# The experts' silu written as a tanh from the exponential's table set and a second product

**Profile.** How to read it: one execution, slowest core, us unless ns; L and a number is a source line. 1 busy time by engine, 2 the same in 40 slices (tenths; PEclk the granted TensorE clock), 3 DMA queues, 4 the chain that set the end, 5 groups by cost and what they waited for, 6 DMA issues and landing times. The chain is left out here.

```text
span 1177.2 us, 14533 instructions
## 1 busy us (share of the span) xinstructions
PE 861.5 (73%) x4024; PEld 563.0 (48%) x4024; DVE 799.6 (68%) x1741; ACT 637.7 (54%) x1007; POOL 710.9 (60%) x619
## 2 busy tenths in 40 slices
PE   4286786855788998778789977668868798725364
PEld 2032332421346766534557653345767788513254
DVE  5478979886867867677877787995635554656501
ACT  1467374572388889549668864244625364313331
POOL 3697878769866557987847587756106631443133
PEclk9698797986889999888889988678979799756577
DMA  9545434336434666745446555332666465100020
GB/s 283 113 123 127 125 105 123 98 98 178 115 112 119 202 185 192 214 119 149 118 137 177 150 172 184 94 94 81 203 203 200 135 173 168 54 24 12 20 69 27
DMA packets 135377, 155.26 MB, mean 132 GB/s; under 512 B 16070, under 2 KB 85823, under 8 KB 135169
## 3 DMA queue, kind: packets, MB, share of 16 engines
q1 hardware_dynamic: 128208, 138.83, 41.5%
q0 software_dynamic: 7088, 15.51, 4.1%
HBM read 134.35 MB, written 23.25 MB: 134 GB/s over the span
## 5 line engine op out<-in xcount | busy, mean ns | idle before, releaser
L559 POOL TENSOR_TENSOR ring<-chan,ring 128x512 f32<-128x512 f32 x256 | 322.8, 1279 | 167.8 <-DVE ps L1178 89.6
L917 PE MATMUL ps<-ring,consts_s 128*128 128x512 f32 x512 | 299.2, 716 | 83.1 <-POOL ring L567 82.9
L668 ACT ACT_TABLE_LOAD x175 | 224.5, 1283 | 57.4 <-PE ps L957 16.6
L707 ACT ACTIVATE ps<-chan,neg_a 128x512 f32<-128x512 f32 x256 | 175.7, 690 | 135.0 <-DVE ring L1186 66.4
L939 PE MATMUL ps<-xgT,w_s 128*112 128x128 f32 x1104 | 202.8, 310 | 49.1 <-DVE act_s L1305 25.4
L917 PEld LDWEIGHTS ps<-ring,consts_s 128*128 128x128 f32 x512 | 108.6, 228 | 214.3 <-POOL ring L567 110.7
L939 PEld LDWEIGHTS ps<-xgT,w_s 128*112 128x112 f32 x1104 | 168.1, 191 | 73.6 <-issue 31.5
L567 POOL TENSOR_TENSOR ring<-ring 128x512 f32<-128x512 f32 x128 | 164.7, 1287 | 0.4
L940 PE MATMUL ps<-sel,bias_s 72*112 72x128 bf16 x552 | 127.7, 231 | 0.0
L1178 DVE TENSOR_TENSOR_SCAN ring<-ps,carry,ring 128x512 f32<-128x512 f32 x64 | 81.9, 1280 | 65.1 <-ACT ps L707 35.9
L1178 DVE TENSOR_TENSOR_SCAN ring<-ps,ring 128x512 f32<-128x512 f32 x64 | 78.0, 1218 | 47.0 <-ACT ps L707 37.3
(11 more groups left out here) (231 smaller groups left out, 1187.5 us busy)
## 6 DMA issues: line engine op xcount, KB each, us to landing
ring<-bc_scratch SPq DMA_DIRECT2D x128, 512.0 KB, 5.7
w_s<-in_w SPq DMA_DIRECT2D x92, 336.0 KB, 3.8
w_s<-in_w SPq DMA_DIRECT2D x92, 168.0 KB, 4.6
xg<-token_scratch SPq DMA_DIRECT2D x20, 256.0 KB, 5.6
expert_scratch<-yo SPq DMA_DIRECT2D x20, 256.0 KB, 5.8
dispatch_scratch<-ring POOLq DMA_DIRECT2D x1, 2064.0 KB, 10.7
chan<-dispatch_scratch SPq DMA_DIRECT2D x8, 258.0 KB, 2.8
res<-in_x SPq DMA_DIRECT2D x8, 256.0 KB, 13.3
```

The lines of the kernel that those rows point to most:

```text
L559: G.tensor_tensor(bx[:, g % UR, :], dtu[:, b % 2, h, :], bc[:, m % BCR, 0, :], ALU.mult)\
L668: S.preload_act_table_set(which)
L707: S.activation(dA[:, h, :], dt[:, b % 2, h, :], ACT.Exp, scale=neg_a[:, h, n:n + 1])\
L917: mm(yacc[:, h, :], ident, hc[:, (b * N + n) % CR, h, :], start=False, stop=(n == N - 1)).then_inc(acc_done, 1)
```

**Timings so far.**

- median of the runs: 1176.18 us
- the profiled execution: 1178.96 us, span 1177.2 us, mean granted clock 0.837
- TensorE (PE) busy: 861.5 us, 73%
- VectorE (DVE) busy: 799.6 us, 68%
- GpSimd (POOL) busy: 710.9 us, 60%
- ScalarE (ACT) busy: 637.7 us, 54%, of it 224.5 us in 175 table loads (L668)

**Computes.**

```python
x = x + mamba(layernorm(x))            # dA = exp(dt * A); h = dA * h + dB * u; y = sum_n h * C
x = x + moe_top2(layernorm(x))         # below
x = x + linear_attention(layernorm(x)) # elu + 1, decay scan, sigmoid gate
x = x + moe_top1(layernorm(x))

def moe_top2(x):                       # 8 experts, I = 336
    for e in range(E):
        h = x @ W1[e] + b1[e]
        a, g = jnp.split(h, 2, axis=-1)
        act = a * jax.nn.silu(g)
        out = out + cw[:, e:e + 1] * (act @ W2[e] + b2[e])
```

**Change tried.** silu(g) = g * sigmoid(g) is computed as 0.5 * g * (1 + tanh(g / 2)). ScalarE makes the tanh. VectorE makes (tanh + 1) * gate, which frees the bank `gate`, and then that times 0.5 times `up`, which frees the bank `up`.

```diff
-            def tables(which):
-
-                if holds != [which]:
-                    S.preload_act_table_set(which)
-                    holds[:] = [which]
+            def tables(first, *others):
+
+                if not holds or holds[0] not in (first, *others):
+                    S.preload_act_table_set(first)
+                    holds[:] = [first]
...
+        LOG_EXP, EXP_TANH, SILU_TANH = "natural_log_exp_and_others", "exp_and_others", "silu_and_others"
+        EXP, TANH = (EXP_TANH, LOG_EXP), (EXP_TANH, SILU_TANH)
...
-                tables(LOG_EXP)
+                tables(*EXP)
                 S.activation(dA[:, h, :], dt[:, b % 2, h, :], ACT.Exp, scale=neg_a[:, h, n:n + 1])\
...
-                    tables(SILU_TANH)
-                    S.activation(sg[:, j % 2, :], gate, ACT.Silu).then_inc(silu_ready, 1)
+                    tables(*TANH)
+                    S.activation(sg[:, j % 2, :], gate, ACT.Tanh, scale=0.5).then_inc(tanh_ready, 1)
...
-                for part, bank, free, made in ((1, gate, silu_ready, gate_done), (0, up, act_ready, gu_done)):
+                for part, bank, free, made in ((1, gate, gate_read, gate_done), (0, up, act_ready, gu_done)):
...
-                    dve.wait_ge(silu_ready, j + 1)
-                    dve.wait_ge(gu_done, j + 1)
+                    dve.wait_ge(tanh_ready, j + 1)
                     if j >= AR:
                         wait_outputs_of(dve, j - AR)
-                    V.tensor_tensor(act_s[:, j % AR, :], up, sg[:, j % 2, :], ALU.mult).then_inc(act_ready, 1)
+                    V.scalar_tensor_tensor(out=act_s[:, j % AR, :], in0=sg[:, j % 2, :], scalar=1.0, in1=gate,
+                                           op0=ALU.add, op1=ALU.mult).then_inc(gate_read, 1)
+                    dve.wait_ge(gate_read, j + 1)
+                    dve.wait_ge(gu_done, j + 1)
+                    V.scalar_tensor_tensor(out=act_s[:, j % AR, :], in0=act_s[:, j % AR, :], scalar=0.5, in1=up,
+                                           op0=ALU.mult, op1=ALU.mult).then_inc(act_ready, 1)
```

More of the change, by code:

```diff
@@ L270, in build_program @@
         gu_done = sem("gate_up_done")
-        silu_ready = sem("silu_ready")
+        tanh_ready = sem("tanh_ready")
+        gate_read = sem("gate_read")
         act_ready = sem("act_ready")
@@ L655, in build_program @@
         S = nc.scalar
-        LOG_EXP, SILU_TANH = "natural_log_exp_and_others", "silu_and_others"
+        LOG_EXP, EXP_TANH, SILU_TANH = "natural_log_exp_and_others", "exp_and_others", "silu_and_others"
+        EXP, TANH = (EXP_TANH, LOG_EXP), (EXP_TANH, SILU_TANH)
         gate, up = ps[0:IC, 4, 0:NJ * TR], ps[0:IC, 5, 0:NJ * TR]
@@ L786, in experts, with experts_tanh @@
                             .then_inc(has_read(f"o{g}", i), 1)
-            def experts_silu(i, k):
+            def experts_tanh(i, k):
                 if k in TILE_AT:
@@ L868, in _ @@
                 for i, k in batches_at(t, D_E):
-                    experts_silu(i, k)
+                    experts_tanh(i, k)
                 for b, k in parts_at(t, D_C):
```

**Predicted.** TensorE was taken to bound the kernel beside the scan. Gaining 12 to 18 us there, losing about 5 us in the last stage, and 3 to 5 us given back by exponentials were summed as 1176 - 16 = 1160 us, range 1141 to 1177.

**After the run.** Change in run time: +0.83%.

The changed kernel took 1187.42 us (1185.86 to 1195.44, 7 runs) where the kernel before took 1179.65 us (7 runs). The medians differ by 8 us; the ratio over all runs is 1.0083, 95% interval 1.0049 to 1.0117, which is about 10 us slower. Later differences go by such ratios, and each is known to about 4 us. The profiled execution has a span of 1183.3 us.

The account below looks back on a forecast made before the run.

Parts of the forecast that it names:

- the loads beside the scan are worth 12 to 18 us: Tiles beside the scan: fewer table loads shorten load, silu, product and the scan's decay wait, saving 12 to 18 us.
- 80 to 90 loads gone: ScalarE's table loads: 80 to 90 of 175 would go, some 110 us of ScalarE, little of it on the path.
- the second product costs nothing of its own: VectorE, each tile: one added product of 0.552 us, 51 us in all, with no separate term in the sum.
- keeps the rest: Beside the scan: VectorE rises to about 88 us of 100, so the waits beyond the 12 to 18 us saved remain.
- freeing the bank later costs some 5 us, in the last stage alone: Last stage, without decays: some 40 tiles lose up to 0.3 us each as gate is freed later, about 5 us.
- the exponentials of attention and routing give back 3 to 5 us of loads: Exponentials of attention and routing, outside the tiles: their table loads give back 3 to 5 us.
- The sum: Whole kernel: the terms together take 16 us from 1176 us, giving 1160 us.
- The way to the other side that it named: Late gate stalls TensorE 0.5 us per last-stage tile, VectorE delays the scan 0.55: 1190 us; slower by over 0.5%: 0.14.

**Why the prediction was wrong.**

It forecast 1160 us, a gain of 16 us, and the kernel became about 10 us slower. The main cause: the second product on VectorE and the late freeing of the gate's bank, which make TensorE wait longer ahead of its tile products, cost 24 us (with an uncertainty of about 6 us), and the prediction had allowed 5 us.

A tile is 128 tokens of one expert; the first matrix product fills the bank `gate`, the second the bank `up`. In the table, "sets alone" is the new choice of table sets with the one product and the early freeing of before; all three variants leave a factor of the silu out, so as to change one thing at a time. A late bank is one that VectorE's product frees, an early one is freed by ScalarE. The first two rows are nearly all beside the scan, and the tiles after it; the waits are TensorE's for the activated product or for ScalarE's silu or tanh.

| stretch (us) | before | sets alone | gate late, one product | gate early, two products | the change |
|---|---|---|---|---|---|
| first to 46th tile | 360.0 | 349.1 | 353.0 | 356.4 | 360.6 |
| 46th to 92nd tile | 302.0 | 295.4 | 304.3 | 302.4 | 305.7 |
| last tile to the end | 168.1 | 170.9 | 170.7 | 170.7 | 172.5 |
| waits for tiles, to the 46th | 20.4 | 22.2 | 27.2 | 27.2 | 30.3 |
| waits for tiles, 46th to 92nd | 17.4 | 14.5 | 25.4 | 22.0 | 25.5 |
| timed, ratio to before | 1 | 0.9882 | 1.0024 | 1.0024 | 1.0083 |

- **That the loads beside the scan are worth 12 to 18 us, by shortening the chain from load to silu to product: near in size, wrong in place and way.** With the new table sets but one product per tile and the bank freed by ScalarE, the kernel took 1166.08 us against 1180.94, 14 us less. It counted 80 to 90 loads gone, and 71 went. Only 10.9 us were gained up to the 46th tile; 6.6 us came after it, where it had seen few loads to save and 16 of the 71 went. And the waits that it wanted gone did not go: TensorE's waits for tiles beside the scan were 20.4 us before and 22.2 us with the sets alone. What fell by 8.7 us were its waits for the inputs and for the scan's output; the 4.4 us for the inputs go with the loads in every variant, while the wait for the scan's output fell also where the loads were kept. That the total came near the forecast gain is in part luck. The Trainium skill, page "ScalarE: Activation LUTs", section "Table sets: the hidden batching unit", lists tanh with the exponential in one set, and the exponential with the logarithm in another; the load counts agree with it. The same page, section "What ACT_TABLE_LOAD costs", puts a load at 1283 ns, and every load of these traces took that; the 2.66 us that it gives for a switch with a drain are not seen here, where a load began 0.02 us after ScalarE's last instruction and the next began 0.01 us behind it.

- **That the second product costs nothing of its own, only that VectorE, rising to 88 us of 100, "keeps the rest" of the waits: wrong, the term that failed.** VectorE rose only to 78 and 84 us of 100, so a count of its busy time showed room; but the tile's product, the scan and the norms stand in one order on it, and whatever comes behind the product can be up to 0.55 us later in each of 92 tiles. With the bank freed early and both products the kernel stood at 1.0024 of before, against 0.9882 with one product: 17 us for 51 us of added VectorE time, a third of it. Of this, 7.3 us fell up to the 46th tile and 7.0 us in the later tiles, and TensorE's waits for tiles rose by 12.5 us over both. It is the tile's banks that came late, and not the scan: TensorE waited 13.4 us for the scan's output before and 7.0 us in the changed kernel.

- **That freeing the bank later costs some 5 us, in the last stage alone: wrong.** With one product and both banks freed by it, the kernel also stood at 1.0024, 17 us above the sets alone, 3.9 us of it up to the 46th tile and 8.9 us in the later ones; the waits for tiles rose by 15.9 us. On top of the second product the late bank still cost 4.2 us up to the 46th tile (356.4 to 360.6) and 3.3 us later. The estimate took only tanh plus product, 1.04 us against 0.49. But the product must also wait for its turn on VectorE. Timeline of the changed kernel, VectorE and TensorE:

```profile
940.01 1.11 DVE L1153 TENSOR_SCALAR x2n<-res,mv_attn,rstd_attn 128x128 f32<-128x128 f32 x4
...
941.04 0.54 DVE L1306 SCALAR_TENSOR_TENSOR act_s<-sg,ps 112x384 f32<-112x384 f32 x1
...
941.73 0.44 PE L941 MATMUL ps<-xgT,w_s 128*112 128x128 f32 x2 [1.17 <-DVE act_s L1306]
```

  TensorE stood idle for 1.17 us until a norm and then the product were done. At the same tile of the kernel before, VectorE was at the same norm, its product came at 942.06 us, and TensorE had gone on to the next gate at 941.42 us, since the silu on ScalarE had freed the bank.

- **That the exponentials of attention and routing give back 3 to 5 us of loads: wrong in sign.** From the last tile to the end the kernel took 172.5 us instead of 168.1 us, with eight loads in both. The exponentials had fetched the logarithm's set in ScalarE's idle time; content with the tanh's set, they left three loads of 1.28 us to logarithms on the path. With exponentials after the last tile asking for the logarithm's set again, and nothing else changed, this stretch took 168.6 us.

- **The sum.** Its terms, 12 to 18 us less 5 us plus 3 to 5 us, have their middle at 14 us; it wrote 16. That changes nothing in the outcome.

- **The way to the other side that it named**, at 1190 us, was the later bank stalling TensorE in the last tiles and VectorE's 0.55 us per tile delaying the scan, together more than the loads. The first half happened in part, in the last tiles (21 waits in 46 tiles) and beside the scan too; the second shows as waits for tiles and not for the scan. The time, 1187 us, is near. The profile before held the sign of it: of 49.1 us of idle time before the tile products, 25.4 us were already waits for VectorE's product, and 11.1 us more were one wait for weights that no variant changed by much. The chain to shorten ran through VectorE, and the change lengthened it there.

The parts sum to the outcome: -14 us for the sets, which already includes the misplaced loads at the end, and 24 us for the products and the bank, 10 us together. How the 24 us split between product and bank is not sharp: apart they cost 17 us each and together 24. Both single figures may be too high, since the variant with the late bank frees it later than the change does, and the one with the early bank starts its first product later.

**What to carry to other kernels.**

Before moving work off an engine to free it, look at which engine the waits of the bounding engine name: here TensorE's, ahead of the tile products, named VectorE more than ScalarE (25.4 us against 12.5); 91 us off ScalarE were worth 14 us and 51 us onto VectorE, with a bank's release moved there, cost 24 us. An operation that releases a buffer inherits the queue of the engine on which it runs, so its delay can be more than its own duration. When a function may be served by several table sets, choose by the next function on the path: a load saved in idle time can come back behind a wait.

**What the runs showed of the hardware.**

An instruction of VectorE over 112x384 elements took 547 ns with one input in PSUM and one in SBUF, and 1021 ns in the mean (524 to 3234) with both in SBUF, beside a busy GpSimd. Timeline of the variant that read the tanh tile twice, VectorE and GpSimd:

```profile
446.64 1.27 POOL L560 TENSOR_TENSOR ring<-chan,ring 128x512 f32<-128x512 f32 x1 [1.89 <-DVE ps L1180]
447.20 1.12 DVE L1306 SCALAR_TENSOR_TENSOR act_s<-sg 112x384 f32<-112x384 f32 x1
447.87 1.58 POOL L568 TENSOR_TENSOR ring<-ring 128x512 f32<-128x512 f32 x1
```

VectorE's instruction ended at 448.32 us, 0.41 us after GpSimd's first had ended, and GpSimd's next took 1.58 us where its mean in the changed kernel is 1.28 us, as if the two took turns. Up to 830 us, with GpSimd at work on the scan, 50 of these products took 1314 ns in the mean; the 42 after it took 671 ns. In all this added 43.6 us to VectorE (its 92 first products took 93.9 us against 50.3). The stretch from the first to the 46th tile took 372.9 us, against 356.4 us with the same freeing of the bank and one operand in PSUM, though there the first product also waits for the second bank. The Trainium skill, page "SBUF — State Buffer", section "Who interferes with whom", says that a VectorE instruction with two inputs in SBUF contends with a GpSimd instruction that reads SBUF, and that one with at most one such input, outside the 2-port modes, does not; both products of the change have one in PSUM, at 547 and 553 ns, and the runs agree.
